# A gated graph layer on one core: the last stage hands its tiles on in halves of eight batches

### Which function is being tuned?

```python
pre_u = jnp.einsum('bud,dk->buk', h_t, W1[:d])
pre_v = jnp.einsum('bvd,dk->bvk', h_t, W1[d:])
hidden = jax.nn.relu(pre_u[:, :, None, :] + pre_v[:, None, :, :] + b1)
S = jax.nn.sigmoid(jnp.einsum('buvk,ko->buvo', hidden, W2)[..., 0] + b2[0])
a_t = jnp.einsum('buv,bud->bvd', S * A_a, h_t)
m_t = jnp.einsum('uv,bud->bvd', A_m, h_t) * h_t
z_t = (beta1 * h_t + beta2 * (jnp.einsum('bvd,de->bve', a_t, Wa) + ba)
       + beta3 * (jnp.einsum('bvd,de->bve', m_t, Wm) + bm))
```

### What was edited?

ScalarE signals after eight batches and again after sixteen. VectorE masks a tile in two instructions of eight batches, each after its own signal. TensorE waits for the first half ahead of batch 0 and for the second ahead of batch 8. GpSimd's add, the number of buffers, the loads and `finish` stay as they are. The count that releases an adjacency buffer is doubled to fit.

```diff
-            RAW, GM, ADJ = 2, 4, 5
+            RAW, GM, ADJ, MASKS = 2, 4, 5, 2
...
+            HB = B // MASKS
...
-                            waits(sp, gate_masked, k - ADJ + 1)
+                            waits(sp, gate_masked, MASKS * (k - ADJ + 1))
...
-                            dve.wait_ge(gate_made, k + 1)
-                            nc.vector.tensor_tensor(masked[k % GM][:], masked[k % GM][:],
-                                                    adj_b[k % ADJ][:].rearrange("p (a v) -> p a v", a=1).broadcast_to([P, B, P]),
-                                                    ALU.mult).then_inc(gate_masked, 1)
+                            for m in range(MASKS):
+                                rows_ = masked[k % GM][:, m * HB:(m + 1) * HB, :]
+                                dve.wait_ge(gate_made, MASKS * k + m + 1)
+                                nc.vector.tensor_tensor(rows_, rows_,
+                                                        adj_b[k % ADJ][:].rearrange("p (a v) -> p a v", a=1).broadcast_to([P, HB, P]),
+                                                        ALU.mult).then_inc(gate_masked, 1)
...
-                            pe.wait_ge(gate_masked, k + 1)
                             for b in range(B):
+                                if b % HB == 0:
+                                    pe.wait_ge(gate_masked, MASKS * k + b // HB + 1)
...
-                            last.then_inc(gate_made, 1)
+                                if (b + 1) % HB == 0:
+                                    last.then_inc(gate_made, 1)
```

### What did one profiled run look like?

How to read it: one execution, slowest core, us unless ns; L and a number is a source line. 1 busy time by engine, 2 the same in 40 slices (tenths; PEclk the granted TensorE clock), 3 DMA queues, 4 the chain that set the end, 5 groups by cost and what they waited for, 6 DMA issues and landing times. The chain is left out here.

```text
span 3892.5 us, 56078 instructions
## 1 busy us (share of the span) xinstructions
PE 3446.5 (89%) x14232; PEld 2666.9 (69%) x14232; DVE 2811.0 (72%) x4788; ACT 2323.3 (60%) x14050; POOL 1845.0 (47%) x2338
## 2 busy tenths in 40 slices
PE   4977877888787848999999999999999999689998
PEld 2655554555555537887888888888888888568887
DVE  4455555555555447999999999999999999545453
ACT  0111111111111117998999999999999999677786
POOL 2222122212111205666676766666666765556674
PEclk9988888899899969999999999999999999899999
DMA  4545554555455667666665766666665665586675
GB/s 153 186 169 195 206 181 173 180 181 212 169 199 202 224 137 171 157 168 157 158 148 121 176 154 168 162 157 153 172 144 145 154 147 136 172 289 221 226 237 186
DMA packets 342893, 685.83 MB, mean 176 GB/s; under 512 B 38783, under 2 KB 252649, under 8 KB 319721
## 3 DMA queue, kind: packets, MB, share of 16 engines
q1 hardware_dynamic: 287024, 587.95, 53.0%
q0 software_dynamic: 21504, 53.31, 4.5%
q10 hardware_dynamic: 34032, 40.90, 3.0%
HBM read 444.01 MB, written 256.18 MB: 180 GB/s over the span
## 5 line engine op out<-in xcount | busy, mean ns | idle before, releaser
L1169 ACT ACTIVATE junk<-psum_a 128x128 f32<-128x128 f32 x6144 | 1611.0, 298 | 233.2 <-PE psum_a L1073 171.5
L1169 ACT ACTIVATION_READ_ACCUMULATOR junk<-psum_a 128x1 f32 x6144 | 1384.3, 228 | 0.0
L1114 DVE TENSOR_REDUCE group_sum<-psum_d 128x56 f32<-128x896 f32 x1024 | 1113.0, 1087 | 83.8 <-PE psum_d L1073 44.5
L1072 PE MATMUL psum_d<-u_t,pk 128*128 128x512 f32 x2560 | 1007.0, 393 | 59.9 <-DMA v_t<-rows_dram 33.4
L1073 PE MATMUL psum_d<-v_t,pk 128*128 128x512 f32 x2560 | 1000.8, 391 | 0.0
L1218 POOL DMA_INDIRECT sum_dram<-total,idx_all x512 | 505.8, 988 | 227.9 <-POOL total L1229 124.1
L1072 PEld LDWEIGHTS psum_d<-u_t,pk 128*128 128x128 f32 x2560 | 482.8, 189 | 182.9 <-issue 47.2
L1072 PE MATMUL psum_a<-u_t,pk 128*128 128x512 f32 x1536 | 606.7, 395 | 0.0
L1073 PE MATMUL psum_a<-v_t,pk 128*128 128x512 f32 x1536 | 600.0, 391 | 0.0
L849 POOL TENSOR_TENSOR own<-whole 128x256 f32<-128x256 f32 x128 | 92.4, 722 | 995.5 <-issue 732.0
L1073 PEld LDWEIGHTS psum_d<-v_t,pk 128*128 128x128 f32 x2560 | 483.1, 189 | 99.1
(11 more groups left out here) (207 smaller groups left out, 4048.3 us busy)
## 6 DMA issues: line engine op xcount, KB each, us to landing
u_t<-rows_dram SPq DMA_DIRECT2D x126, 1024.0 KB
rows_dram<-split SPq DMA_DIRECT2D x128, 512.0 KB, 3.3
sum_dram<-zero SPq DMA_DIRECT2D x128, 512.0 KB, 4.9
pk<-pick_dram SPq DMA_DIRECT2D x512, 128.0 KB, 2.8
raw<-sum_dram SPq DMA_DIRECT2D x64, 1024.0 KB, 5.2
v_t<-rows_dram SPq DMA_DIRECT2D x36, 1024.0 KB, 12.9
whole_dram<-whole SPq DMA_DIRECT2D x128, 256.0 KB, 3.7
pick_dram<-pick SPq DMA_DIRECT2D x128, 256.0 KB, 2.0
```

Source lines behind the costliest of these rows:

```text
L1072: nc.tensor.matmul(dst, pk[n % PKS][:, at:at + P], part(u_t[k % 2][:], b, LB), start=True, stop=False)
L1114: nc.vector.tensor_reduce(out_[:, :, 1:EG], in_[:, :, GW:LATE].rearrange("p b (g k) -> p b g k", k=GW), AX, ALU.add, apply_absolute_value= ...
L1169: last = nc.scalar.activation(junk[:, a % RING_A, k * LATE:(k + 1) * LATE], psum_a[a % RING_A][:, k * LATE:(k + 1) * LATE], ACT.Abs, accum ...
```

### What were the times without the change?

| what | value |
|---|---|
| median of three runs | 3890.39 us (3889.17 to 3900.15) |
| the profiled execution's own time | 3894.27 us |
| its span in the profile | 3892.5 us |
| products of the last stage, PE L1487 | 465.0 us busy, 2048 records, mean 391 ns |
| gates, ACT L1513 | 398.8 us busy, 1024 instructions, mean 480 ns |
| adds, POOL L1451 | 314.9 us busy, 64 instructions, mean 4926 ns |
| masks, DVE L1471 | 197.1 us busy, 64 instructions, mean 3081 ns |

### What was expected?

TensorE's products bound a round, and a loop of waits its seven boundaries. 18 us off the loop plus 12 us of clock made 30 us at most; 27 were taken, giving 3863 us, range 3855 to 3878.

### What happened to the run time?

Run time stayed within half a per cent, down by 0.33%.

The kernel with the change took 3881.61 us (median of ten runs, 3874.64 to 3883.87), the kernel before beside it 3890.65 us (3888.01 to 3900.15). The medians lie 9.0 us apart. The ratio is 0.9967, with a 95% interval of 0.9958 to 0.9977, which is 12.8 us of 3890.65; the quotient of the two medians, 0.9977, lies at the interval's upper end. The change made the kernel faster, by a third to a half of the 27 us that were forecast, and the time lies above the forecast's range. The profiled execution's span fell from 3892.5 to 3880.5 us.

What follows compares the result with a forecast made beforehand.

Steps and rivals of the forecast that it cites:

- The loop: At seven round boundaries, products release GpSimd's last add, then of_v's load, add, gates, mask and finish; TensorE idles 2.91 us.
- The step that failed: At each of seven boundaries, only half the mask, about 2.6 us, stays between last gate and finish; saves 18 us.
- The first boundary: It follows a long wait for loads: counted among the seven that save 2.6 us, but keeps its clock loss.
- TensorE's idle time was to fall to 0.3 us: At the seven round boundaries, 2.6 us off the loop leaves TensorE idle about 0.3 us instead of 2.91 us.
- the clock to stay up at four boundaries: After the shorter idle time, four of the first five boundaries keep full clock, saving 3.0 us each, another 12 us.
- The counted way to a slower end: Each half takes 5.19 us beside GpSimd and delays it equally: 2.6 us more at seven boundaries, 3909 us; slower, chance 0.04.

### Why was the prediction right in its direction and wrong in its size?

The measured outcome is 0.9967 of the time before, 9.0 us less by the medians and 12.8 us by that ratio, where 27 were forecast. Its main cause: a VectorE mask and a GpSimd add do not run side by side, so that the halved first mask of a round still ended only about 1 us behind an add, and its second half took 4.75 us where 2.6 were counted on. With GpSimd's third add of a round held back until both halves of the first mask were done, the second half took 1.23 us and the kernel 0.9933 of the time before (0.9907 to 0.996); its 3867.41 us lie inside the range that was forecast for the change.

The gain that is left comes mainly from the halved last mask of a round, which no longer lies in front of the next round's first add. With only the last tile of each round in halves the kernel was as fast as with all (0.9967, 0.9955 to 0.9979). With only the first tile in halves it gained nothing beyond its interval (0.9994, 0.9981 to 1.0008). Most of this gain came by the clock: in the profile with only the last tile in halves, TensorE's idle time was 3.6 us shorter than before in sum and the loss to the clock 12.3 us smaller. Why the clock stayed up there is not shown.

- The loop was named rightly. At a boundary TensorE runs dry and waits for the load of of_v, the add, the gates, the mask and the first bank of `finish`. After the change it still waits there, 1.6 to 2.3 us at each of the six later boundaries.
- The step that failed: "Only the second half, about 2.6 us by half of 5.19, is left between the last gate and finish". The 5.19 us were halved as if they were work. They were about 3 us of standing still behind an add and 2.1 us of work, and halving cuts only the work. From the last gate to `finish` it took 4.70 us instead of 5.20. With GpSimd's third add of a round held back until the mask was done, the half took 1.23 us and a whole mask 2.29 us, beside a busy ScalarE in both. The trace of before could have told: masks that met no add took 2.29 us, and those that began during an add took up to 5.60 us.
- What was not forecast: the round's first add fell from 5.08 to 4.56 us, since the last tile's mask ended before the add began. That is as large a saving as the one at the mask. Together a boundary gained 1.1 us and not 2.6, 6.5 us at the six later ones and not 15.6.
- The first boundary was counted with 2.6 us and gained nothing: from the stage's first add to its start it took 97.2 us after and 97.1 us before.
- TensorE's idle time was to fall to 0.3 us, and with it the clock to stay up at four boundaries, 12 us. The idle time fell to about 2.0 us only, and yet at those four the loss fell from 11.7 to 1.7 us. The term came near its size without the condition that it was given, which is luck. The trace of before spoke against that condition already: a boundary of 3.33 us lost 2.8 us to the clock and one of 3.32 us nothing. The first boundary changed by 0.15 us, and the sixth, which had lost nothing before, lost 1.7 us, so that the clock gave 8.4 us in all.
- The counted way to a slower end, each half taking the whole 5.19 us and holding up GpSimd by as much, came half true: the second half took nearly that long, but it did not come on top of the first, and GpSimd's adds at the boundary took 10.7 us instead of 11.1 us a pair.

What stays open is what decides whether the clock falls at a boundary. The length of the idle time does not settle it: with only the first tile in halves, one boundary of 2.41 us lost 1.5 us and the next of 2.42 us lost nothing, and the kernel with only the last tile in halves idled longer than the changed one at the later boundaries (14.8 against 11.9 us) and lost less to the clock (2.3 against 6.2 us). These losses come from one profile for each kernel. The mean granted clock of the timed runs points the same way: 0.948 in 54 runs of the kernel before, 0.949 to 0.951 in the four kernels that halve the last tile (44 runs), and 0.948 in the 22 runs where the last tile stayed whole and the first or the six inner ones were halved.

### What carries over to other kernels?

Before an instruction's time is halved in a forecast, look for the same instruction elsewhere in the trace: if it is much shorter where the neighbouring engine rests, the difference is waiting, and cutting the work leaves it. Where VectorE and GpSimd both read two tiles from SBUF, place their instructions so that the one on the critical path does not begin just behind the start of the other; moving a short one out of the way of the loop's first long one can be worth as much as shortening the loop's own, here about 0.5 us a boundary each. Holding GpSimd back for a VectorE instruction paid where that instruction was cut in halves (0.9933) and not where it was whole (0.9999), so the held engine's own slack has to be counted too.

### What did the runs show of the hardware?

- VectorE's mask and GpSimd's add exclude one another for whole instructions. A half mask took 1.23 us alone and 4.75 us when it began 3.7 us ahead of an add's end; an add took 4.56 us alone and 5.08 us behind the end of a mask.
- The steps of `finish`, which read one operand from PSUM, were not held up: in the kernel after all 64 took 0.67 to 0.69 us, those at the boundary at 3641.50 us with a GpSimd add under way and those at the end with GpSimd idle. The Trainium skill's page "SBUF — State Buffer", section "Who interferes with whom", says that a VectorE instruction with at most one SBUF input, outside its 2-port modes, does not contend with GpSimd. The trace agrees, by these numbers.
- Two halves of a mask cost little more than a whole when nothing is in the way: twice 1.23 us against 2.29 us, 0.17 us a tile.
- A fall of the granted clock behind a boundary did not always cost the same over the 55.49 us of a round: 2.8 to 3.0 us in five rounds of the kernel before, 2.80 us in one round of the kernel after and 1.69 us in two.
